# Second attention in a ViT layer: two streams one unit apart, and idle products at the turn to the experts

### What is the reference?

```python
h = _rmsnorm(x, ln1_w)
q = (h @ wq.T) ...; k = (h @ wk.T) ...; v = (h @ wv.T) ...
q = q * cos + _rotate_half(q) * sin
k = k * cos + _rotate_half(k) * sin
...
scores = jnp.where(causal, einsum(q, k) / sqrt(HD), -1e+30)
att = softmax(scores)
x = x + (att @ v) @ wo.T
flat = _rmsnorm(x, ln2_w).reshape(-1, Cx)
probs = softmax(flat @ router_w.T)
tp, ti = top_k(probs, 2)
weights = sum(tp / (sum(tp) + 1e-09) * one_hot(ti))
for e in range(8):
    hh = silu(flat @ w1[e].T) * (flat @ w3[e].T)
    out = out + weights[:, e:e + 1] * (hh @ w2[e].T)
return x + out
```

### What does the change do?

In the second attention each stream gets semaphores of its own (`lanes`) in place of one count over both, and the calls of all four engines, from the scan stage to the first expert tiles, are written out one by one in a new order in place of the loops. Stream 0 is about a pair ahead of stream 1. The norm of pieces 0, 1 and 2, stream 0's logits and its routing stand between the last units of stream 1. The query tails on GpSimd are also moved up, and its sum over a stream is waited for by stream. The on-buffer, the logits and the doubled inputs are at other places. The six idle products of piece 3 in the scan stage go, and 19 new ones stand between stream 1's last products and the third expert tile.

```diff
+        def lanes(name, per):
+            return [Lane(f"{name}_{st}", per) for st in range(2)]
...
-        on = [t[:, 2, 0:2 * S].rearrange("q (r s) -> q r s", r=2) for t in t4]
+        on = [t[:, 2, HW:HW + 2 * S].rearrange("q (r s) -> q r s", r=2) for t in t4]
...
+        def dup_bank(st, q):
+            return 5 if st else (2, 1, 3)[q]
...
# ScalarE
-                for w in range(2 * U2):
-                    attn2_exp(w)
-                    if w >= 2:
-                        attn2_out(w - 2)
-                attn2_out(2 * U2 - 2)
-                attn2_out(2 * U2 - 1)
-                norm(3, 1)
...
+                attn2_out(0, 11)
+                attn2_out(1, 8)
+                attn2_exp(1, 10)
+                attn2_exp(1, 11)
+                attn2_out(1, 9)
+                square(3, 1)
+                square(3, 2)
+                log(3, 3, 1, rstd, 1, 1.0)
+                root(3, 1, rstd)
+                log(3, 3, 2, rstd, 1, 1.0)
+                root(3, 2, rstd)
+                attn2_out(1, 10)
+                inputs_high(0, 0)
+                router_exp(0)
+                attn2_out(1, 11)
+                inputs_high(0, 1)
+                inputs_high(0, 2)
+                square(3, 3)
+                log(3, 3, 3, rstd, 1, 1.0)
+                root(3, 3, rstd)
+                weights_high(0, 0)
+                router_exp(1)
+                weights_out(0)
                 silu(0)
                 silu(1)
-                weights_high(0, 0)
-                weights_out(0)
...
# VectorE
+                attn2_weights(1, 11)
+                attn2_values(1, 2)
+                residual(1, 2)
+                scale(3, flat, 1)
+                scale(3, flat, 2)
+                route(0, 0)
...
+                route(0, 7)
+                attn2_values(1, 3)
+                route(0, 8)
+                route(0, 9)
+                inputs_low(0, 2)
+                residual(1, 3)
+                route(0, 10)
...
+                route(0, 16)
+                route(0, 17)
+                scale(3, flat, 3)
+                weights_low(0, 0)
+                route(1, 0)
+                route(1, 1)
                 gate(0)
                 gate(1)
-                weights_low(0, 0)
...
# TensorE
-                idle_products(0, 14)
-                states_out(0)
-                idle_products(3, 2)
-                centred(1, h2, 0)
-                idle_products(3, 2)
-                states_out(1)
-                var(1, 0)
-                idle_products(3, 2)
...
-                for w in range(4):
-                    score2(w)
-                for w in range(2 * U2 + 2):
-                    if w < 2 * U2:
-                        turn2(w)
-                    if w + 4 < 2 * U2:
-                        score2(w + 4)
-                    if 1 <= w <= 2 * U2:
-                        value2(w - 1)
-                    if last_kind(w - 2):
-                        project2(w - 2)
-                for h in range(4):
-                    var(3, h)
...
+                def idle_on(b, n):
+                    for _ in range(n):
+                        mm(PS[:, b, 0:HW], avg, piece(xn, 0), start=True, stop=True)
...
+                idle_products(0, 14)
+                states_out(0)
+                states_out(1)
...
+                queries(3)
+                score2(0, 0)
+                score2(0, 1)
+                keys(3)
+                values_in2(1)
+                score2(0, 2)
+                turn2(0, 0)
+                score2(0, 3)
+                score2(1, 0)
...
+                turn2(1, 10)
+                var(3, 1)
+                project2(1, 2)
+                var(3, 2)
+                value2(1, 9)
+                router(0)
+                doubled(0, 0)
+                turn2(1, 11)
+                value2(1, 10)
+                doubled(0, 1)
+                value2(1, 11)
+                idle_on(6, 3)
                 first_products(0)
+                doubled(0, 2)
+                project2(1, 3)
+                idle_on(6, 4)
+                var(3, 3)
+                idle_on(6, 3)
                 first_products(1)
                 weights_rows(0, 0)
+                router(1)
+                idle_on(6, 3)
                 broadcast(0)
+                idle_on(6, 6)
                 for n in range(2, N + BATCH):
```

More of the change, by code:

```diff
@@ L149, in half, with __init__, at @@
                 return r * (2 * self.per) + h * (self.per // 2) + n
+        class Lane:
+            def __init__(self, name, per):
+                self.sem, self.per = ctx.enter_context(nc.semaphore(name)), per
+            def at(self, r, n):
+                return r * self.per + n
+        def lanes(name, per):
+            return [Lane(f"{name}_{st}", per) for st in range(2)]
         def one(name):
@@ L487, in _ @@
                 rotated(1, 2)
+                tail_queries(0)
                 rotated(0, 3)
+                tail_queries(1)
                 rotated(1, 3)
[L491 to L499, removed]
+                stream_sum(0)
+                stream_sum(1)
                 for n in range(0, N, BATCH):
@@ L645, in mask_k, with attn2_exp @@
                     h = NH * hf
[L646 to L657, removed]
+                    A(first(km[st][:, h]), first(k2[st][:, :]), ACT.Copy, scale=cst[:, C_HM + h:C_HM + h + 1]).then_inc(s_km[st].sem, 1)
+                def attn2_exp(st, u):
                     b, p, e = PS[:, 4 * st + u % 2], pw[st][u % 2], ex[st][:, u % 2]
[L659 to L662, removed]
+                    act.wait_ge(s_m2[st].sem, s_m2[st].at(r, u + 1))
+                    if u >= 2:
+                        act.wait_ge(s_t2[st].sem, s_t2[st].at(r, u - 1))
+                        act.wait_ge(s_i2[st].sem, s_i2[st].at(r, u - 1))
                     if u % KINDS < 2:
@@ L724, in silu @@
                     A(sg[:, n % 2], PS[:, n % 2, 0:CW], ACT.Silu).then_inc(s_sg.sem, 1)
+                square(1, 0)
+                statistics(0)
+                square(1, 1)
+                statistics(1)
+                square(1, 2)
+                statistics(2)
+                square(1, 3)
+                statistics(3)
+                mask_k(0, 0)
+                mask_k(1, 0)
+                values_out(0)
+                attn2_exp(0, 0)
+                attn2_exp(0, 1)
+                values_out(1)
@@ new lines, in _ @@
+                mask_k(0, 1)
+                mask_k(1, 1)
+                attn2_exp(0, 2)
+                attn2_out(0, 0)
+                attn2_exp(0, 3)
+                attn2_exp(1, 0)
+                attn2_out(0, 1)
+                attn2_exp(1, 1)
+                attn2_out(0, 2)
+                attn2_exp(0, 4)
+                attn2_exp(1, 2)
+                attn2_exp(0, 5)
+                attn2_out(0, 3)
+                attn2_out(1, 0)
+                attn2_exp(0, 6)
+                attn2_out(0, 4)
@@ new lines, in _ @@
+                attn2_out(1, 1)
+                attn2_exp(1, 3)
+                attn2_out(0, 5)
+                attn2_exp(0, 7)
+                attn2_out(1, 2)
+                attn2_out(0, 6)
+                attn2_exp(1, 4)
+                attn2_exp(0, 8)
+                attn2_out(1, 3)
+                attn2_exp(0, 9)
+                attn2_out(0, 7)
+                attn2_exp(1, 5)
+                attn2_out(1, 4)
+                attn2_exp(1, 6)
+                attn2_out(0, 8)
+                attn2_exp(0, 10)
@@ new lines, in _ @@
+                attn2_out(1, 5)
+                attn2_exp(1, 7)
+                attn2_exp(0, 11)
+                attn2_out(0, 9)
+                attn2_out(1, 6)
+                attn2_exp(1, 8)
+                square(3, 0)
+                attn2_exp(1, 9)
+                attn2_out(0, 10)
+                attn2_out(1, 7)
+                log(3, 3, 0, rstd, 1, 1.0)
+                root(3, 0, rstd)
+                attn2_out(0, 11)
+                attn2_out(1, 8)
+                attn2_exp(1, 10)
@@ L856, in _, with scale @@
                         attn1_close(w - 2)
-                def scale(n, dst):
+                def scale(n, dst, h):
                     s = norms[n]
-                    for h in range(4):
-                        dve.wait_ge(s["rs"].sem, s["rs"].half(r, 1, h))
-                        V.tensor_tensor(piece(dst, h), bank(h, 0) if n < 2 else piece(h3, h), piece(rstd, h), ALU.mult).then_inc(s["nx"].sem, 1)
-                scale(0, xn)
+                    dve.wait_ge(s["rs"].sem, s["rs"].half(r, 1, h))
+                    V.tensor_tensor(piece(dst, h), bank(h, 0) if n < 2 else piece(h3, h), piece(rstd, h), ALU.mult).then_inc(s["nx"].sem, 1)
+                for h in range(4):
+                    scale(0, xn, h)
                 dve.wait_ge(s_rot, 1)
@@ L919, in _ @@
[L919 to L934, removed]
@@ L936, in attn2_max, with masked @@
-                def attn2_max(w):
-                    st, u = w % 2, w // 2
```

(257 more changed lines are left out.)

181 lines of the change are left out of this document (67 added, 114 removed).

### What does the profiler show before the change?

One profiled execution on the slowest core, in us unless ns is written; L12 is line 12 of the kernel. 1 busy time (PEld: TensorE's weight loads), 2 busy tenths in 40 slices (PEclk: granted clock), 3 DMA queues, 4 the chain that ended last, 5 costly groups with the idle time before them and its releaser, 6 DMA issues.

```text
span 982.5 us, 16189 instructions
## 1 busy us (share of the span) xinstructions
PE 882.8 (90%) x5438; PEld 624.7 (64%) x5438; DVE 770.2 (78%) x1728; ACT 519.8 (53%) x1630; POOL 221.6 (23%) x257
## 2 busy tenths in 40 slices
PE   3988898999998899799989889889998988988998
PEld 2666456777666545687766555477875654557786
DVE  7778776999668777699956887679996688758986
ACT  5724775544472477544447157654446435764444
POOL 8045001222105400122200630022220143011222
PEclk9999997999989999899989999979999899998999
DMA  5000000000100000000010000000000000000000
GB/s 185 2 1 0 1 1 1 1 2 13 37 1 1 0 2 0 1 2 1 13 37 2 1 1 1 1 0 2 6 8 13 2 0 1 1 1 1 1 14 13
DMA packets 11602, 9.11 MB, mean 9 GB/s; under 512 B 9856, under 2 KB 10112, under 8 KB 11520
## 3 DMA queue, kind: packets, MB, share of 16 engines
q1 hardware_dynamic: 11520, 8.08, 3.0%
HBM read 5.72 MB, written 2.36 MB: 8 GB/s over the span
## 4 chain that ended last, share of the span: by engine, by line
PE 66%; DVE 25%; ACT 5%; issue 3%; POOL 1%; DMA 0%; DVEq 0%
PE PS L1453 10%; PE PS L1440 5%; PE PS L1444 5%; PE PS L1445 4%; PE PS L1316 4%; PE PS L1441 4%; DVE km L933 3%; PE PS L1348 3%; PE PS L1331 2%; PE PS L1182 2%; PE PS L1206 2%; PE PS L1151 2%; PE PS L1193 2%; DVE t L871 2%; DVE t L885 2%
## 5 line engine op out<-in xcount | busy, mean ns | idle before, releaser
L724 ACT ACTIVATE sg<-PS 128x384 f32<-128x384 f32 x264 | 129.2, 491 | 166.0 <-PE PS L1441 160.9
L1090 DVE TENSOR_TENSOR tg<-sg,PS 128x384 f32<-128x384 f32 x264 | 143.3, 548 | 14.1 <-ACT sg L724 10.5
L507 POOL TENSOR_TENSOR km<-tg,km 128x384 f32<-128x384 f32 x88 | 89.0, 1011 | 286.6 <-DVE tg L1090 232.7
L1099 DVE TENSOR_TENSOR km<-tg,km 128x384 f32<-128x384 f32 x176 | 124.5, 707 | 9.8 <-ACT km L718 3.9
L1453 PE MATMUL PS<-km,w2t 128*64 128x192 f32 x1056 | 105.3, 335 | 2.5 <-DVE km L1099 2.5
L666 ACT ACTIVATE t<-PS,ex 128x128 f32<-128x128 f32 x256 | 90.3, 372 | 30.8 <-DVE ex L944 30.8
L1440 PE MATMUL PS<-xs,w1h 128*128 128x384 f32 x264 | 102.0, 386 | 0.0
L1444 PE MATMUL PS<-xs,w3h 128*128 128x384 f32 x264 | 95.2, 361 | 2.3 <-DVE tg L1090 2.3
L1441 PE MATMUL PS<-xs,w1l 128*128 128x384 f32 x264 | 90.9, 344 | 0.0
L1445 PE MATMUL PS<-xs,w3l 128*128 128x384 f32 x264 | 90.8, 344 | 0.0
L1453 PEld LDWEIGHTS PS<-km,w2t 128*64 128x64 f32 x1056 | 68.0, 136 | 31.5 <-issue 21.0
(11 more groups left out here) (202 smaller groups left out, 1912.4 us busy)
## 6 DMA issues: line engine op xcount, KB each, us to landing
img<-in_x_dram SPq DMA_DIRECT2D x8, 288.0 KB, 3.9
out_dram<-ot SPq DMA_DIRECT2D x16, 144.0 KB, 2.4
km<-in_up_dram SPq DMA_DIRECT2D x2, 704.0 KB, 7.9
wt<-in_small_dram SPq DMA_DIRECT2D x1, 704.0 KB, 6.3
cst<-in_consts_dram SPq DMA_DIRECT2D x1, 544.0 KB, 4.7
w2t<-in_down_dram SPq DMA_DIRECT2D x1, 352.0 KB, 8.9
km<-in_small_dram SPq DMA_DIRECT2D x1, 192.0 KB, 5.0
km<-in_experts_dram SPq DMA_DIRECT2D x1, 64.0 KB, 6.0
```

The costliest lines, as they stand in the source:

```text
L507: nc.gpsimd.tensor_tensor(hh[:, n % HH], tg[:, n % 3], wbs[:, c % 2], ALU.mult).then_inc(s_hp.sem, 1)
L724: A(sg[:, n % 2], PS[:, n % 2, 0:CW], ACT.Silu).then_inc(s_sg.sem, 1)
L1090: V.tensor_tensor(tg[:, n % 3], sg[:, n % 2], PS[:, 2 + n % 2, 0:CW], ALU.mult).then_inc(s_tg.sem, 1)
L1099: V.tensor_tensor(hh[:, n % HH], tg[:, n % 3], wbs[:, c % 2], ALU.mult).then_inc(s_hd.sem, 1)
```

### What were the times without the change?

| | before |
|---|---|
| time, median of 3 runs | 981.71 us (977.43 to 982.12) |
| profiled execution: its own time | 984.26 us |
| profiled execution: span | 982.5 us |
| mean granted TensorE clock | 0.961 |
| TensorE products busy | 882.8 us (90%) |
| VectorE busy | 770.2 us (78%) |
| ScalarE busy | 519.8 us (53%) |
| GpSimd busy | 221.6 us (23%) |
| chain that ended last | TensorE 66%, VectorE 25%, ScalarE 5%, issue 3%, GpSimd 1% |

### What happened to the run time?

New time over old: 0.9837, so faster.

| | before | after |
|---|---|---|
| time, median | 981.91 us (977.43 to 982.92) | 964.97 us (963.98 to 966.11) |
| ratio, 95% interval | | 0.9837 (0.9804 to 0.9869) |
| profiled execution: its own time | 984.26 us | 964.69 us |
| profiled execution: span | 982.5 us | 962.8 us |
| mean granted TensorE clock | 0.961 | 0.971 |

A forecast was written before the change was run, and what follows sets the result against it. TensorE bounds inside the attention, a chain through the engines at both ends; 6.3 - 2.5 + 2 - 0.8 = 5 us a round, 20 us in four rounds, gives 961 us, range 942 to 982.

The forecast's parts named there:

- The turn: From the last unit's transposes to the first gate product: 12.5 instead of 18.8 us, 6.3 less a round.
- The last unit: End of attention: stream 1's last unit about 2.5 us later, by stream 0's norm, logits and doubling on TensorE and VectorE.
- The overlapped start and the clock: Start of the attention overlapped and a clock that falls less: together bring back about 2 us a round.
- The idle products not hidden: Nineteen added idle products take 9.4 us a round, nearly all in gaps; 0.8 us taken as exposed.
- The six idle products taken out of the scan stage: Scan stage: removing six idle products gives nothing back, as idle time fills their place.

The follow-up runs named there:

- the tail in series: Changed kernel with stream 0's norm, logits, doubling and routing put back behind stream 1's last unit, its lead and 19 idle products kept; 1011.42 us, ratio 1.0308.

### Why was the prediction right, and where its terms were off?

The forecast was 961 us, 942 to 982, faster; the time is 964.97 us.

**Main cause.** The gain is the overlap of stream 0's norm, logits, input doubling, routing and expert weights with stream 1's last units. With the lead of stream 0 kept but this work put back behind both streams, in its old order, the kernel took 984.35 us, the same as before (ratio 1.0014, 0.999 to 1.0038). With the overlap, on the same chip, it took 966.87 us. The kernel with the lead alone has no idle products at the turn and a granted clock of about 0.6 there; but the changed kernel without its 19 idle products, clock 0.73 to 0.90 in the turn, still took 962.29 us (on another chip, where the kernel before took 982.73). So it isn't the idle products that make the difference. The overlap shortens the turn from 18.6 to 14.5 us, and the weights finished ahead of the first gate product shorten the experts' stretch from 84.9 to 82.8 us.

**What bounds.** The prediction said that TensorE sets the pace inside the attention and a chain through the engines at its end. That holds. In the kernel with the lead alone TensorE was busy only 5.95 of 10 us in stream 1's last units at full clock; the changed kernel puts stream 0's work there, and the last copy of the attention comes at the same place in both, 58.7 and 58.8 us after the first score. So the overlapped work costs the last unit nothing.

**The turn, forecast 6.3 us shorter, to 12.5 us.** It went from 18.6 to 14.5 us, 4.1 less. The forecast was 10 us for stream 1's output, residual, norm and logits and 2.5 us for the Silu table and its first product. In the second round the first part, to the end of stream 1's router exponential, took 11.4 us and the last, from the table load to the first gate product, 1.8 us. The first part held two waits that weren't counted: 0.6 us for idle products and an input doubling ahead of stream 1's last projection, and 0.8 us for VectorE, which was still in stream 0's routing when stream 1's norm was ready (the scaling began at 397.31). Between the two parts lie 1.3 us that the forecast left out: ScalarE waited 0.8 us for the broadcast of the expert weights, which stands behind three idle products on TensorE, and took 0.5 us to copy it. On the other hand a gain was overlooked: the experts' stretch fell from 84.9 to 82.8 us. With the weights' broadcast done ahead of the first gate product, TensorE began the third expert tile 0.2 us after that product and not 2.0 to 2.2 us, and VectorE the first weighted product 1.8 us after it and not 2.8 to 3.0. That it goes with this order and not with the clock is shown by four kernels: without idle products at the turn the stretch is 83.7 and 82.8 us, with the tail in series but the weights still first 82.8 us; with the old order it is 84.9 us, in the lead alone and also in the kernel before with 19 idle products added, at a clock of 1.00. Turn and experts together gave 6.2 us.

**The last unit, forecast 2.5 us later.** The size was near, but the reason given, stream 0's work in the way, was wrong. The attention did grow, from 55.9 to 58.8 us, but with the lead alone it grew as much, to 58.7: it is the price of the lead and its order. The first score comes 1.3 us earlier (39.8 to 38.5 us after the scan stage's start). Net, the last copy comes 1.6 us later in a round of the changed kernel, and 0.6 us with the lead alone, where the first score came at 37.6 us.

**The overlapped start and the clock, forecast to bring back 2 us.** This step missed: the start brought 1.3 us and the clock nothing that shows. The clock in the turn rose from 0.73 to 0.81 before to 1.00, but with the 19 idle products taken out it was 0.73 to 0.90 and the kernel took 962.29 us (ratio 0.980, 0.9753 to 0.9848), no slower than with them. With 19 idle products added to the kernel before, the turn fell by 0.5 us in the traced execution and the kernel was not faster (ratio 1.0043). The turn is a chain of short instructions on three engines. In the second round half clock made stream 1's logits 1.99 us instead of 1.19, but without idle products TensorE had only 8.21 us of work in 14 us even at a mean clock of 0.73, and what it lost was less than what the idle products ahead of real ones had held up.

**The idle products not hidden, forecast 0.8 us a round.** The traces show 1.2 us: the turn is 14.5 us with them and 13.3 without, the effect of the clock included.

**The six idle products taken out of the scan stage, forecast to give nothing back.** The runs don't contradict this, and they don't settle whether taking them out cost something. The granted clock did fall in that stage, from 1.00 to 0.66 and 0.82 in two stretches of 10 us, behind a wait of TensorE that grew from 1.8 to 3.3 us. With the six put back the wait stayed and the clock fell as well; the stage was 1.3 us shorter in three rounds and 2.0 us longer in one, and in the mean no shorter than in the kernels without them (37.6 us both). The kernel took 960.77 us (ratio 0.9788, 0.976 to 0.9816), against 964.97 us with overlapping intervals, and the trace doesn't show where that comes from.

**The sum.** By stretches it is -1.3 + 2.9 - 4.1 - 2.1 - 0.3 = -4.9 us for a round of the profiled executions, the last term from a stage that the change doesn't touch; the measured medians give 4.2 us. The forecast of 5 us a round was near in part by luck, because errors cancelled: the turn gained 2.2 us less than forecast, and the experts 2.1 us that weren't forecast.

### What carries over to other kernels?

A lead of one stream over another was worth nothing here by itself (984.35 us against 982.99): it cost at the end of the attention what it gave at the start. It paid when work that had stood behind both streams was moved under the last units of the one that follows, so count the gain from that work and not from the lead. Idle products for the clock did not pay in a chain of short steps on several engines, where those ahead of a real product hold it up (the turn took 14.5 us with them and 13.3 without). And look at every round before a difference of 1 us in a stretch is put down to an edit: the scan stage took 35.9 to 38.6 us in kernels that have the same code there.

### What did the runs show of the hardware?

**VectorE held up by GpSimd.** The change moved GpSimd's sum over stream 1 under the routing, and one routing step of 0.25 us took 1.40 us beside it:

```profile
394.10 1.41 POOL L503 TENSOR_TENSOR h<-h 128x576 f32<-128x576 f32 x1 [11.33 <-DVE h L1026]
394.21 1.40 DVE L1068 TENSOR_TENSOR rs<-rs 96x96 f32<-96x96 f32 x1
```

The Trainium skill, page "SBUF — State Buffer", section "Who interferes with whom", says that a VectorE instruction with two SBUF inputs contends with a GpSimd instruction that reads SBUF, and that the contention is an exclusive lock. This trace agrees: the step has two inputs in SBUF, began 0.11 us after GpSimd's sum and ended 0.10 us after it. The 1.15 us lie in the turn, in the routing that keeps stream 1's scaling waiting. It wasn't tried what another place for the sum is worth.

**A stage that no edit touched took 38.5 to 43.2 us.** From the last gate product to the next round's scan stage the work is the same in all kernels, and its length goes with the granted clock. Busy time by stretch of the kernel without idle products at the turn, behind the second and the third round of one execution:

```profile
484.70:523.20 38.50, 34.62 (x308) 23.52 (x308) 23.45 (x68) 25.94 (x98) 0.00 (x0) 1.00 0.10 24
714.20:757.40 43.20, 39.34 (x307) 26.49 (x307) 23.54 (x68) 25.91 (x98) 0.00 (x0) 0.88 0.04 8
```

Before the change the stage took 41.4 to 41.5 us in every round at 0.92. In the traced execution of the kernel before with idle products added it took 38.5, 43.2 and 38.5 us. If other executions of that kernel had 43.2 us in the other two places as well, they would take 9.4 us more; that would account for 986 us against 976, though not for 991, and only one execution of it was traced. What makes the clock fall in one round of this stage and not in the next stays open. It also means that differences of 5 us between kernels can come from this stage, and that the stretches of the trace are the better evidence for the parts that were changed.
